# Seven half-block products for the third product too, in pairs 2 to 4 of the layers h1 and h2

**Trace summary.** How to read it: one execution, slowest core, us unless ns; L and a number is a source line. 1 busy time by engine, 2 the same in 40 slices (tenths; PEclk the granted TensorE clock), 3 DMA queues, 4 the chain that set the end, 5 groups by cost and what they waited for, 6 DMA issues and landing times.

```text
span 2436.6 us, 36022 instructions; the slowest of 8 cores (2435.0 to 2436.6 us)
## 1 busy us (share of the span) xinstructions
PE 2417.8 (99%) x12402; PEld 1194.9 (49%) x12402; DVE 1346.3 (55%) x1778; ACT 553.3 (23%) x801; POOL 206.2 (8%) x410
## 2 busy tenths in 40 slices
PE   7999999999999999999999999999999999999999
PEld 5646444445544444554444444444554444455444
DVE  6835866684444445444446677864444364444454
ACT  5750233331111111111110255411111111111100
POOL 1100000000100000000100000100010000001000
DMA  8921688655465654546659744555556546555685
GB/s 220 225 44 25 116 147 143 126 97 93 75 101 87 104 95 82 92 79 99 109 95 186 143 87 87 86 96 87 87 90 110 87 78 102 89 87 90 101 151 117
DMA packets 81357, 256.80 MB, mean 105 GB/s; under 512 B 8224, under 2 KB 16928, under 8 KB 80928
## 3 DMA queue, kind: packets, MB, share of 16 engines
q0 software_dynamic: 53712, 195.59, 48.9%
q1 hardware_dynamic: 27472, 58.91, 9.3%
HBM read 429.06 MB, written 20.97 MB: 185 GB/s over the span
## 4 chain that ended last, share of the span: by engine, by line
PE 97%; DMA 1%; DVE 1%; issue 1%; ACT 0%; POOL 0%; DVEq 0%; SPq 0%; ACTq 0%; POOLq 0%
PE ps L921 63%; PE ps L794 16%; PE ps L974 6%; PE ps L731 3%; PE ps L695 2%; PE ps L903 2%; PE ps L709 2%; PE ps L765 1%; DMA blk<-wkt 1%; DVE blk L1457 1%; PE ps L676 1%; DMA blk<-x_tm 0%; PE ps L747 0%; PE ps L998 0%; PE ps L773 0%
## 5 line engine op out<-in xcount | busy, mean ns | idle before, releaser
L921 PE MATMUL ps<-blk,ring 128*128 128x512 f16 x7280 | 1584.5, 379 | 2.2 <-DVE tu L1619 2.1
L921 PEld LDWEIGHTS ps<-blk,ring 128*128 128x128 f16 x7280 | 712.0, 98 | 847.1 <-issue 6.1
L794 PE MATMUL ps<-blk,ring 128*128 128x512 f16 x1792 | 390.4, 379 | 0.1
L794 PEld LDWEIGHTS ps<-blk,ring 128*128 128x128 f16 x1792 | 175.2, 98 | 211.9 <-issue 1.1
L511 POOL DMA_DIRECT2D ring<-h_t x256 | 135.2, 532 | 1381.1 <-PE ps L921 750.4
L1786 DVE TENSOR_TENSOR tb<-ps,ta 128x512 f32<-128x512 f32 x72 | 49.8, 691 | 289.0 <-PE ps L921 288.8
L1801 DVE TENSOR_TENSOR ring<-ring 128x2048 f16<-128x2048 f16 x72 | 88.2, 1225 | 129.5 <-PE ps L921 129.5
L974 PE MATMUL ps<-blk,ring 128*128 128x256 f16 x1344 | 158.5, 273 | 0.0
L1261 ACT ACTIVATE blk<-ps,cst 128x512 f16<-128x512 f32 x64 | 44.0, 687 | 463.3 <-PE ps L921 463.3
L974 PEld LDWEIGHTS ps<-blk,ring 128*128 128x128 f16 x1344 | 131.5, 98 | 30.6
L1735 DVE TENSOR_TENSOR ring<-ring 128x2048 f16<-128x2048 f16 x72 | 88.0, 1222 | 103.6 <-DMA ring<-h_t 103.6
(11 more groups left out here) (120 smaller groups left out, 1584.6 us busy)
## 6 DMA issues: line engine op xcount, KB each, us to landing
ring<-h_t POOLq DMA_DIRECT2D x256, 512.0 KB, 7.0
ring<-w_t POOLq DMA_DIRECT2D x96, 512.0 KB, 9.5
blk<-x_tm SPq DMA_DIRECT2D x32, 512.0 KB, 8.5
blk<-x_fm SPq DMA_DIRECT2D x16, 512.0 KB, 8.9
part_fm<-blk SPq DMA_DIRECT2D x16, 512.0 KB, 5.3
blk<-part_fm SPq DMA_DIRECT2D x32, 256.0 KB, 20.2
out_fm<-blk SPq DMA_DIRECT2D x31, 256.0 KB, 8.0
ring<-wqkv_t POOLq DMA_DIRECT2D x8, 512.0 KB, 9.8
```

The lines of the kernel that those rows point to most:

```text
L794: m = pe.matmul(out, left, right, start=(k in (1, 2, 5) and c == 0), stop=(c == 3), skip_group_check=k not in (1, 2, 5))
L921: m = pe.matmul(bank(k, G), w[:, kc * 128:(kc + 1) * 128], chunk(OPERAND[layer][k], kc), start=(first and kc == 0), stop=(kc == 15), skip_ ...
```

**Old kernel.**

- time, median of 4 runs: 2439.54 us (2437.94 to 2540.42)
- the profiled execution: 2438.17 us, span of the slowest core 2436.6 us
- PE busy: 2417.8 us (99%)
- PE weight loads: 1194.9 us (49%)
- DVE busy: 1346.3 us (55%)
- ACT, POOL busy: 553.3 us (23%), 206.2 us (8%)
- PE's share of the chain that ended last: 97%
- loads ring<-h_t, 512 KB each: 256, median 7.0 us from issue to landing
- granted clock of PE, each core: 1.00

**Computes.**

```python
h = silu(tlin(x, w1_w, w1_s)) * tlin(x, w2_w, w2_s)      # 1024 -> 4096
h = gelu(tlin(h, h1_w, h1_s), approximate=False)         # 4096 -> 4096
h = gelu(tlin(h, h2_w, h2_s), approximate=False)         # 4096 -> 4096
return x + attention(xn) + tlin(h, w3_w, w3_s)           # tlin(x, w, s) = einsum('bsi,oi->bso', x, w) * s
```

**Patch.** Product 3 of both groups of a pair is replaced by seven half-block products too, in the pairs 1, 2 and 3 (groups 2 to 7) of h1 and h2, in both halves t. `inner`, `inner_weights` and `inner_add` take x, 4 or 3. For x = 3 the weights are the two A12 quarters, the operand is that of product 3, the intermediate sums of weights take one more ring item (inner3), and a quarter of the operand is kept in DRAM and brought back. Both sets run in the group after the pair: the first half-block product of each before product 1, then the others, and product 5 behind them all. `group_parts` tells the ring when each part is done. Some semaphores are merged.

```diff
-XPAIRS = 6
+PAIRS = {4: (0, 6), 3: (1, 4)}
@@ group_parts @@
+    four, three = (g > 0 and paired(x, G - 1) for x in (4, 3))
+    run = four and where(G - 1)[2] % 2 == 1
+    inner = (3.6 if three else 1.8) if run else 0
+    end = start + 7 - four - three + inner
+    fifth = start + 4 - four - three + (inner if three else inner - 0.5 if run else 0)
+    parts = [("S1", fifth), ("A11", end - 0.6), ("A21", end)]
+    four, three = paired(4, G), paired(3, G)
+    if not four:
         return parts + [("A22", end + 2), ("A12", end + 3)], end
+    low = where(G)[2] % 2
+    begin = end if low else end + (5 if three else 6)
+    if three:
+        parts += [("A22", begin + 3.8 + 0.25 * low), ("A12", begin + 4.3 + 0.25 * low)]
+        return parts + ([("inner4", begin + 3.8), ("inner3", begin + 4.3)] if low else []), end
...
@@ PE group @@
                 if run:
-                    inner(1, G - 1)
+                    inner(4, 1, G - 1)
+                    if paired(3, G - 1):
+                        inner(3, 1, G - 1)
                 product(1, G, w, True)
                 if g > 0:
                     finish(G - 1)
                     if run:
                         for k in (6, 5, 2, 7):
-                            inner(k, G - 1)
-                        fifth(G)
-                        inner(3, G - 1)
-                        inner(4, G - 1)
+                            inner(4, k, G - 1)
+                        if paired(3, G - 1):
+                            for k in (6, 5, 2, 7):
+                                inner(3, k, G - 1)
+                            inner(4, 3, G - 1)
+                            inner(4, 4, G - 1)
+                            inner(3, 3, G - 1)
+                            inner(3, 4, G - 1)
+                            fifth(G)
+                        else:
+                            fifth(G)
+                            inner(4, 3, G - 1)
+                            inner(4, 4, G - 1)
@@ DVE group @@
                     if run:
-                        inner_add(1, G - 1)
-                    early_sums(G)
-                    if not run:
-                        second_sum(G)
-                    rest_21_12(G - 1)
...
+                        inner_add(4, 1, G - 1)
+                    if both:
+                        inner_add(3, 1, G - 1)
+                        for k in (6, 5, 2):
+                            inner_add(4, k, G - 1)
+                        inner_weights(4, 4, G - 1)
+                        inner_add(4, 7, G - 1)
+                        for k in (6, 5, 2):
+                            inner_add(3, k, G - 1)
+                        inner_weights(3, 4, G - 1)
+                        inner_add(3, 7, G - 1)
+                        early_sums(G)
+                        second_sum(G)
+                        for x in (4, 3):
+                            inner_add(x, 3, G - 1)
+                            inner_add(x, 4, G - 1)
```

More of the change, by code:

```diff
@@ L58, in where, with paired, pair_number, unpaired_count @@
     return t, layer, g - LAYER_BASE[layer]
-def paired(G):
+def paired(x, G):
     _, layer, j = where(G)
-    return layer < 2 and j < 2 * XPAIRS
-def pair_number(G):
+    return layer < 2 and PAIRS[x][0] <= j // 2 < PAIRS[x][1]
+def pair_number(x, G):
     t, layer, j = where(G)
-    return (t * 2 + layer) * XPAIRS + j // 2
-def unpaired_count(G):
-    return sum(not paired(i) for i in range(G + 1))
+    return (t * 2 + layer) * (PAIRS[x][1] - PAIRS[x][0]) + j // 2 - PAIRS[x][0]
+def unpaired_count(x, G):
+    return sum(not paired(x, i) for i in range(G + 1))
+def paired_count(x, G):
+    return sum(paired(x, i) for i in range(G + 1))
 def inner_count(n, k):
@@ L110, in group_parts @@
     G = t * NG + g
[L111 to L116, removed]
-        return parts + [("A22", end + 2), ("A12", end + 3)], end
-    if where(G)[2] % 2 == 0:
-        return parts + [("A22", end + 9.5), ("A12", end + 2)], end
-    return parts + [("A22", end + 3.8), ("A12", end + 3.3), ("inner", end + 3.5)], end
+    four, three = (g > 0 and paired(x, G - 1) for x in (4, 3))
[6 more added lines that the diff above has]
+    if not four:
+        return parts + [("A22", end + 2), ("A12", end + 3)], end
+    low = where(G)[2] % 2
[3 more added lines that the diff above has]
+        return parts + ([("inner4", begin + 3.8), ("inner3", begin + 4.3)] if low else []), end
+    parts += [("A22", begin + 4.5 + 0.25 * low), ("A12", end + 2.3)]
+    return parts + ([("inner4", begin + 4.5)] if low else []), end
 def ring_order():
@@ L224, in build_program @@
     xn1_h = nc.dram_tensor("xn1", [128, DC * TT], F16).ap()
-    kept_h = nc.dram_tensor("kept", [128, 2048], F16).ap()
+    kept_h = {x: nc.dram_tensor(f"kept{x}", [128, 2048], F16).ap() for x in (4, 3)}
     RING = ring_order()
@@ L328, in bank, with moved_count, operand_count, inner_bank @@
             return ps[:, n * 512:(n + 1) * 512]
[L330 to L343, removed]
+        def moved_count(x, L):
+            return 32 * L + {3: 16, 4: 32}[x]
+        def operand_count(x, L, n):
+            return 8 * L + {4: 0, 3: 4}[x] + n
+        def inner_bank(x, k):
+            return ps[:, INNER_BANK[x][k] * 512:INNER_BANK[x][k] * 512 + 256]
+        def operand_quarter(x, layer, r, h):
+            return block(OPERAND[layer][x]).rearrange("p (c t) -> p c t", c=16)[:, 8 * r:8 * r + 8, 256 * h:256 * h + 256]
+        def inner_sum(x, layer, n):
+            return chunk(RESULT[layer][{2: 11, 3: 12, 4: 21}[n]], 2 * PAIRS[x][1], 4).rearrange("p (c t) -> p c t", c=8)
+        def pair_result(x, layer):
+            return chunk(RESULT[layer][22], 2 * PAIRS[x][1], 4).bitcast(F32)
         last_banks = [ps[:, b * 512:b * 512 + 256] for b in (4, 5)]
@@ L461, in ring_done @@
                 return [(s_P[5], G + 1), (s_S[2], G + 1)]
[L462 to L468, removed]
+            if kind in ("inner4", "inner3"):
+                x = int(kind[-1])
+                return [(s_in[x], inner_count(pair_number(x, G), 3))]
+            if kind == "A21":
+                return [(s_P[7], G + 1)]
+            x = {"A22": 4, "A12": 3}[kind]
+            if paired(x, G):
+                return [(s_in[x], inner_count(pair_number(x, G), 4 if n % 2 else 3))]
+            return [(s_P[x], unpaired_count(x, G))]
         fills = {}
@@ L596, in load_part, with keep_quarter, bring_back @@
                 sp.dma_start(out=pt[n % 8], in_=part_h[r, col]).then_inc(s_pt[n % 8], 16)
-            def keep_quarter(t, layer):
+            def keep_quarter(x, t, layer):
                 L = t * 2 + layer
-                sp.wait_ge(s_T[4], t_count(t, layer, 3))
-                sp.dma_start(out=kept_h.rearrange("p (c t) -> p c t", c=8), in_=operand_quarter(layer, 0, 1)
-                             ).then_inc(s_keep, 16)
-                sp.wait_ge(s_keep, 16 * (L + 1))
-                sp.wait_ge(s_in, inner_count(L * XPAIRS + XPAIRS - 1, 5))
-                sp.dma_start(out=operand_quarter(layer, 0, 1), in_=kept_h.rearrange("p (c t) -> p c t", c=8)
+                if x == 4:
+                    sp.wait_ge(s_T[4], t_count(t, layer, 3))
+                elif layer:
+                    sp.wait_ge(s_g[22], result_count(group_of(t, 0, 15)))
+                else:
+                    sp.wait_ge(s_h[22], unit_count(t, 15))
+                sp.dma_start(out=kept_h[x].rearrange("p (c t) -> p c t", c=8), in_=operand_quarter(x, layer, 0, 1)
+                             ).then_inc(s_keep, 16)
+                sp.wait_ge(s_keep, moved_count(x, L))
+            def bring_back(x, t, layer):
+                L = t * 2 + layer
+                last = pair_number(x, group_of(t, layer, 2 * PAIRS[x][1] - 1))
+                sp.wait_ge(s_in[x], inner_count(last, 5))
+                sp.dma_start(out=operand_quarter(x, layer, 0, 1), in_=kept_h[x].rearrange("p (c t) -> p c t", c=8)
                              ).then_inc(s_back, 16)
-                sp.wait_ge(s_back, 16 * (L + 1))
+                sp.wait_ge(s_back, moved_count(x, L))
             for t in range(2):
-                keep_quarter(t, 0)
-                keep_quarter(t, 1)
+                for layer in range(2):
+                    keep_quarter(3, t, layer)
+                    keep_quarter(4, t, layer)
+                    bring_back(3, t, layer)
+                    bring_back(4, t, layer)
                 sp.wait_ge(s_P[7], group_of(t, 1, 15) + 1)
@@ L616, in sp_program @@
                     sp.wait_ge(s_P[2], group_of(0, 1, 15) + 1)
-                    sp.dma_start(out=xn_buf[0], in_=xn1_h).then_inc(s_load, 16)
+                    sp.dma_start(out=xn_buf[0], in_=xn1_h).then_inc(s_save, 16)
                 for n in range(16 * t, 16 * t + 8):
@@ L925, in product, with inner @@
                     m.then_inc(s_P[k], 1)
-            def inner(k, G):
+            def inner(x, k, G):
                 t, layer, j = where(G)
-                g, n, L = G % NG, pair_number(G), t * 2 + layer
```

(219 more changed lines are left out.)

85 lines of the change are left out of this document (45 added, 40 removed).

**Forecast.** PE alone was taken to bound the kernel where the change acts; 126 us of idle PE at two late loads, less 9.6 us saved on products, gave 2556 us, with a range of 2530 to 2580 us.

**Outcome.**

| | before | after |
|---|---|---|
| time, median | 2438.1 us | 2609.55 us |
| ratio after / before | | 1.07, 95% interval 1.0687 to 1.0713 |
| profiled execution, its span | 2438.17 us, 2436.6 us | 2608.47 us, 2606.9 us |
| PE busy | 2417.8 us | 2460.0 us |
| PE not busy (span less busy) | 18.8 us | 146.9 us |

The kernel is 171 us slower, and the span of the profiled execution 170.3 us longer. (Undisturbed executions are compared throughout: in some others the cores of one die show a lower clock, with any of these kernels, and of the two kernels with one load early one execution each was undisturbed.)

The account below looks back on a forecast made before the run.

Parts of the forecast that it names:

- Saving on PE: In each of 12 pairs, 6.91 us of block products give way to 6.11 us of half-block products: 0.80 us, 9.6 in all.
- Which parts come late: In groups running the half-block products, A11 gets the old A11's slot, A22 one free only after half-block product 3; both late.
- Size of the stops: Idle PE per run: about 4.8 us at A11, about 5.7 us for A22 before product 5; 126 us over 12 runs.
- DVE: Extra DVE work fits beside PE, since every add is shorter than the half-block product it follows.
- the sum itself: Whole kernel: 10.5 us of idle PE a run, 12 runs, 126 us; less 9.6 us saved.
- The way to the other side: Ring slots fall otherwise, both loads come early, only the saving is left: 2430 us; faster by over 0.2% had chance 0.07.

**Why the prediction was wrong.**

The main cause of the 171 us: with both sets of half-block products all nine ring slots are taken, and in 12 groups the slot rule gives the slot that comes free first to S1, which only DVE writes, and later ones to A11 and A22, which have to be loaded. PE stood still 51.3 us for A11 and 77.3 us for S1 behind A22, and behind each stop it worked for 3 to 6 us at a clock of 1.2 GHz, 49 to 51 us more. With other slots for those parts of the same 12 groups, and nothing else changed, the kernel took 0.9978 of the time of before (0.9966 to 0.9989).

The forecast was 2556 us (2530 to 2580), slower; the kernel took 2609.55. The direction and the two late loads were right, one term was missing.

- Saving on PE: forecast 0.80 us a pair, 9.6 us. With both loads early the period of a pair fell from 47.55 to 46.80 us, and a core without waits for S1 saved 9.6 us of its span (2435.6 to 2426.0). Right.
- Which parts come late: worked out from the slot rule, A11 and A22. Right: with A11 alone given an earlier slot (2534.11 us) only its stop vanished, with A22 alone (2513.06 us) only the other.
- Size of the stops: forecast 4.8 and 5.7 us a run, 126 us in all. (By the rows used, 989.05 - 984.36, the first is 4.7.) Measured 51.3 / 12 = 4.3 and 77.3 / 12 = 6.4 us, 128.6 us in all: one was forecast too long and one too short, and that they cancel is luck. The load of A22 took 6.8 to 7.6 us in the chain's first three runs; the forecast had 6.2 to 7.0 us plus its issue. On the four cores that ended first the stops for S1 came to 60.0 to 62.0 us; what made this load slower on the others is not shown. (Its source is f32, so a load reads 1 MB of HBM for the 512 KB that it writes.)
- DVE: forecast to fit beside PE. Right; with both loads early it was busy 88 us longer (1346.3 to 1434.5), and none of PE's waits for S1 (3.6 us in all) was in one of the 12 groups.
- The step that failed is the sum itself: "Together 10.5 us a run, 12 runs, 126 us; less 9.6 us" counts an idle microsecond as one microsecond. It left out what a stop does to the matmuls behind it. Before the change PE never stopped in this stretch and its clock was 1.00 throughout, so no row of it showed the lower level. After it the clock was at 0.50 for 2.9 to 5.9 us of the work behind each of the 24 stops. The term is 49 us by the run in which PE was kept at work through the stops: clock 1.00, 2569.46 us, 40 us less than with an idle PE, with 129.5 us of added matmuls and no slot free sooner. The 96 us that PE worked at 0.50 agree: half of them, an estimate, is 48 us.
- The books of the profiled executions: the span grew by 170.3 us. 128.1 us of it is PE not busy (18.8 to 146.9), less 9.6 us of work; 51.8 us are left, about what the slower matmuls cost.

The trace of before did hold a warning, at its very start. PE began with a wait of 11.67 us for data, and the matmuls behind it (count, shortest, median and longest ns of one, first and last start) were slow at first. The 128x512 ones took up to 634 ns, as they do behind the stops, and from 15.4 us on none took over 382:

```profile
L647 PE MATMUL ps<-blk x11: 263/528/634, 11.7 to 14.7; 128*128 128x512 f16 x4, 128*128 128x385 f16 x4, 128*128 128x128 f16 x2, 128*128 128x257 f16 x1
L647 PE MATMUL ps<-blk x35: 216/328/382, 15.4 to 21.2; 128*128 128x385 f16 x13, 128*128 128x512 f16 x13, 128*128 128x257 f16 x5, 128*128 128x128 f16 x4
```

The Trainium skill, in "TensorE: Matmul & The Clock Gate", section "HAM oscillation — how this bites in real kernels", tells of this: waits for DMA between matmuls let the clock fall to its lower level, and the work behind each wait starts slow. These traces agree, with 24 stops of 3.9 to 7.4 us and a cost of about 2 us each on top, but for one thing: behind 8 of the stops the work started at 1.00 and the clock fell up to 1.3 us later.

The way to the other side, that both loads come early and the kernel takes 2430 us, is not what this change does, but its number was near: with both loads early the undisturbed executions were at 0.9978 x 2438.59 = 2433 us.

**What to carry to other kernels.**

When a change keeps buffers longer, count the live ones at the fullest point and follow the rule that hands them out: a buffer that is only written by a compute engine may take the late slot, a loaded one needs its slot one load time ahead. If TensorE comes to stand still, price the stop at its length and, where it is as long as these (3.9 to 7.4 us), add the slower matmuls behind it; here it was 128.6 us of stops and 49 us more. Rows in which the engine starts behind some other long wait, if only at the kernel's start, can show before the change that such work starts slow. A table of granted clock in short windows behind a wait shows this at once, where the shares of a whole page hide it (a mean clock of 0.974).

**What the runs showed of the hardware.**

- Behind each of 24 stops of 3.9 to 7.4 us PE worked for 2.9 to 5.9 us at a granted clock of 0.50. At 16 of them the clock was low when PE took up work, at 8 it fell up to 1.3 us later. Waits of up to 1.6 us, in the kernel with both loads early and in the one with added matmuls, left it at 1.00.
- At 0.50 matmuls of 128x512 started 427 ns apart, at 1.00 216 ns. The first 16 half-block matmuls behind a load took 3.36 us in place of 1.75.
- Matmuls of no use, with a constant left operand, keep the clock at 1.00: adding 600 of them (129.5 us) in place of idle time made the kernel 40 us faster.
- All eight cores at 99% PE busy held a granted clock of 1.00 in the undisturbed executions, before and with both loads early.
